# Mixer: each token projected once, and its half for the next token moved down one row by DMA

### What is the reference?

```python
proj = u @ w_in.T                       # z, x, B, C, dt, A, trap, angles
def step(carry, inp):
    sr, si, px = carry                  # px: x of the token before
    alpha = jnp.exp(A_t * dt_t)[:, :, None, None]
    beta = ((1.0 - tr_t) * dt_t)[:, :, None, None] * alpha
    gamma = (tr_t * dt_t)[:, :, None, None]
    base = bt[:, None, None, :] * (px[..., None] * beta + xt[..., None] * gamma)
    ...
    return ((sr, si, xt), y)
```

### What does the change do?

Each sequence is projected once. Two sequences share a bank: `tokens` now has a pair q (0 or 1) and fills one bank with both. VectorE multiplies the bank with beta of the next token into `xnext`, and with gamma into `w_tok`. SyncE moves `xnext` down one partition into `prev` by two transfers from SBUF to SBUF, of rows 0 to 111 and 112 to 126 (2 KB a row); row 0 of `prev` stays zero. GpSimd adds `prev` to `w_tok` in one operation of 128x512 per pair. The beta shares are moved up one partition once, by one more transfer, before the first product. The order of SyncE's and GpSimd's work around it changes too. The features and the skip term read the same input as before, without its zero column.

```diff
-        shares = sb("shares", [P, NSEQ, 2, HEADS])
-        gamma, beta = shares[:, :, 0, :], shares[:, :, 1, :]
+        shares = sb("shares", [P, 2, NSEQ, HEADS])
+        gamma, beta = shares[:, 0], sb("beta", [P, NSEQ, HEADS])
...
-        xhl = sb("xhl", [P, 2, 2, GS, P + 1], F32R)
+        xhl = sb("xhl", [P, 2, 2, GS, P], F32R)
+        prev = sb("prev", [P, 2, D_INNER])
...
-        xg = sb("xg", [P, 2, 2, D_INNER])
-        w_tok = sb("w_tok", [P, 2, D_INNER])
+        w_tok = sb("w_tok", [P, GS, D_INNER])
+        xnext = sb("xnext", [P, 2, D_INNER])
...
+            sp.wait_ge(s_share, 6)
+            sp.dma_start(shares[0:P - 1, 1], beta[1:P]).then_inc(s_later, 16)
             sp.wait_ge(s_stored, 32)
+            for loaded in s_prev:
+                loaded.prime(sp)
+
+            def load_prev(g, q):
+                sp.wait_ge(s_xg.sem, s_xg.at(g, 2 * q))
+                sp.sem_inc(sp_passed, 1)
+                sp.wait_ge(s_w.sem, s_w.at(g, q - 1))
+                for rows_of in (slice(0, 112), slice(112, P - 1)):
+                    sp.dma_start(prev[rows_of.start + 1:rows_of.stop + 1, :, :], xnext[rows_of, :, :]).then_inc(s_prev[q].sem, 16)
 
             def group(g, par, left):
                 sp.wait_ge(s_res.sem, s_res.at(g - 2, 0))
                 sp.dma_start(xres[par][:, :, :], d["x"].rearrange("(b t) d -> t b d", t=P)[:, bass.ds(g * GS, GS), :])\
                     .then_inc(s_x.sem[par], 16)
                 if left:
-                    for b in range(GS):
+                    load_row(sp, g + 1, 0)
+                load_prev(g, 1)
+                if left:
+                    for b in range(1, GS):
                         load_row(sp, g + 1, b)
+                    load_prev(g + 1, 0)
...
+            load_prev(0, 0)
...
-            def inputs_of(g, b):
-
-                pool.wait_ge(s_xg.sem, s_xg.at(g, b))
-                pool.wait_ge(s_y.sem, s_y.at(g, b - 2))
-                pool.tensor_tensor(w_tok[:, b % 2, :], xg[:, b % 2, 0, :], xg[:, b % 2, 1, :], ALU.add).then_inc(s_w.sem, 1)
+            def inputs_of(g, q):
+
+                pool.wait_ge(s_xg.sem, s_xg.at(g, 2 * q + 1))
+                pool.wait_ge(s_prev[q].sem, s_prev[q].at(g))
+                w = w_tok[:, 2 * q:2 * q + 2, :]
+                pool.tensor_tensor(w, w, prev[:, :, :], ALU.add).then_inc(s_w.sem, 1)
 
             def normalise(g):
 
...
                     steps_of(pool, g + 2)
                 if not left:
                     part_third(pool, a, 0, 1)
-                inputs_of(g, 2)
-                if left:
-                    for b in range(GS - 1):
+                if left:
+                    causal(pool, g + 1, 0)
+                inputs_of(g, 1)
+                if left:
+                    for b in range(1, GS):
                         causal(pool, g + 1, b)
                 else:
                     part_third(pool, a, 0, 0)
-                inputs_of(g, 3)
-                if left:
-                    causal(pool, g + 1, GS - 1)
+                if left:
                     if left == 1:
                         pool.memset(a.first[1][:, :, :].bitcast(F32), TWO_ONES).then_inc(a.ones, 1)
-                    for b in range(2):
-                        inputs_of(g + 1, b)
+                    inputs_of(g + 1, 0)
...
-            def inputs_of(g, b):
-
-                dve.wait_ge(s_xx.sem, s_xx.at(g, b))
-                dve.wait_ge(s_w.sem, s_w.at(g, b - 2))
-                dve.tensor_tensor(xg[:, b % 2, :, :].rearrange("p s (h e) -> p (s h) e", h=HEADS),
-                                  (PX0, PX1)[b % 2][:, :].rearrange("p (s h e) -> p (s h) e", s=2, h=HEADS),
-                                  bc(shares[:, bass.ds(g * GS + b, 1), :, :].rearrange("p o s h -> p (o s h)")[:, :, None],
-                                     [P, 2 * HEADS, HD]), ALU.mult).then_inc(s_xg.sem, 1)
+            def inputs_of(g, q):
+
+                dve.wait_ge(s_xx.sem, s_xx.at(g, q))
+                dve.wait_ge(s_prev[1 - q].sem, s_prev[1 - q].at(g - 1 + q))
+                for s, dst in ((1, xnext[:, :, :]), (0, w_tok[:, 2 * q:2 * q + 2, :])):
+                    if s == 0:
+                        dve.wait_ge(s_y.sem, s_y.at(g - 1, 2 * q + 1))
+                    dve.tensor_tensor(dst.rearrange("p b (h e) -> p (b h) e", h=HEADS),
+                                      (PX0, PX1)[q][:, :].rearrange("p (b h e) -> p (b h) e", b=2, h=HEADS),
+                                      bc(shares[:, s, bass.ds(g * GS + 2 * q, 2), :].rearrange("p b h -> p (b h)")[:, :, None],
+                                         [P, 2 * HEADS, HD]), ALU.mult).then_inc(s_xg.sem, 1)
 
             def group(g, par, left):
                 if left:
                     split_lo(dve, g + 1, 1 - par)
                 for b in range(GS):
-                    if b:
-                        inputs_of(g, b)
+                    if b == 1:
+                        inputs_of(g, 1)
...
-            dve.wait_ge(s_share, 6)
+            dve.wait_ge(s_later, 16)
...
-            def tokens(g, par, b):
-
-                bank = (PX0, PX1)[b % 2]
-                pe.wait_ge(s_xg.sem, s_xg.at(g, b - 2))
-                if b == 1:
+            def tokens(g, par, q):
+
+                bank = (PX0, PX1)[q]
+                pe.wait_ge(s_xg.sem, s_xg.at(g - 1, 2 * q + 1))
+                if q == 1:
                     pe.wait_ge(s_res.sem, s_res.at(g - 1, 0))
-                for shift in range(2):
+                for b in range(2):
                     for n, (a, v) in enumerate(((0, 0), (0, 1), (1, 0))):
-                        mm = pe.matmul(bank[:, shift * D_INNER:(shift + 1) * D_INNER], xhl[:, par, a, b, 1 - shift:P + 1 - shift],
+                        mm = pe.matmul(bank[:, b * D_INNER:(b + 1) * D_INNER], xhl[:, par, a, 2 * q + b, :],
                                        w_x[:, v, :], start=(n == 0), stop=(n == 2))
                 mm.then_inc(s_xx.sem, 1)
...
-                pe.wait_ge(s_w.sem, s_w.at(g, b))
+                pe.wait_ge(s_w.sem, s_w.at(g, b // 2))
                 for h in range(HEADS):
                     mm = pe.matmul((PY0, PY1)[h // 2][64 * (h % 2):64 * (h % 2) + 64, b * P:(b + 1) * P],
-                                   w_tok[:, b % 2, h * HD:(h + 1) * HD], mix[:, b % 2, h, :],
+                                   w_tok[:, b, h * HD:(h + 1) * HD], mix[:, b % 2, h, :],
...
-                    tokens(g, par, b)
+                    if b == 1:
+                        tokens(g, par, 1)
                     scores(g, par, b)
                     back(g, b - 1)
```

More of the change, by code:

```diff
@@ L354, in mixer @@
         rows = sb("rows", [P, GS, HEADS, P])
-        s_xx = sem("x_mm", GS)
+        s_xx = sem("x_mm", 2)
         s_g = sem("g_mm", 2 * GS)
         s_exp = sem("expo_ready", GS * HEADS)
-        s_xg, s_w = sem("xg_ready", GS), sem("w_ready", GS)
+        s_xg, s_w = sem("xg_ready", 4), sem("w_ready", 2)
+        s_prev = [sem(f"prev_loaded{q}", 1, 32) for q in range(2)]
+        sp_passed = ctx.enter_context(nc.semaphore("mixer_sp_passed"))
+        s_later = ctx.enter_context(nc.semaphore("later_shares"))
         s_mix = sem("mix_ready", GS)
@@ L362, in mixer @@
         c_rot = sb("c_rot", [P, 2, 2, GT])
-        s_zero = ctx.enter_context(nc.semaphore("x_zero_columns"))
         act_passed = ctx.enter_context(nc.semaphore("mixer_act_passed"))
@@ L385, in split_hi @@
             act.sem_inc(act_passed, 1)
-            act.activation(xhl[:, par, 0, :, 1:], xT[:, bass.ds(g * GS, GS), :], ACT.Copy).then_inc(s_hi.sem, 1)
+            act.activation(xhl[:, par, 0], xT[:, bass.ds(g * GS, GS), :], ACT.Copy).then_inc(s_hi.sem, 1)
         def steps_of(pool, g):
@@ L406, in split_lo @@
             dve.wait_ge(s_hi.sem, s_hi.at(g))
-            dve.tensor_tensor(xhl[:, par, 1, :, 1:], xT[:, bass.ds(g * GS, GS), :], xhl[:, par, 0, :, 1:].bitcast(F32),
+            dve.tensor_tensor(xhl[:, par, 1], xT[:, bass.ds(g * GS, GS), :], xhl[:, par, 0].bitcast(F32),
                               ALU.subtract)\
@@ L431, in features @@
                 for n, (i, v) in enumerate(((0, 0), (0, 1), (1, 0))):
-                    mm = pe.matmul(bank[0:m, :], w[:, i, :], xhl[:, par, v, :, 1:], start=(n == 0), stop=(n == 2))
+                    mm = pe.matmul(bank[0:m, :], w[:, i, :], xhl[:, par, v], start=(n == 0), stop=(n == 2))
                 mm.then_inc(s_feat.sem, 1)
@@ L595, in _ @@
                 theta(pe, 0)
-                pe.wait_ge(s_zero, 1)
                 features(pe, 0, 0, (0, 1))
@@ L634, in _ @@
                     s.prime(dve)
-                dve.memset(xhl[:, :, :, :, 0:1].bitcast(F32), 0.0).then_inc(s_zero, 1)
+                dve.memset(prev[0:1, :, :], 0.0)
+                dve.memset(shares[:, 1], 0.0)
                 for h in range(2):
@@ L828, in group @@
                     part_third(pool, a, 1, 1)
+            coefficients(pool, 1)
+            betas(pool, 1)
             for b in range(2):
```

(7 more changed lines are left out.)

### What does the profiler show before the change?

How to read it: one execution, slowest core, us unless ns; L and a number is a source line. 1 busy time by engine, 2 the same in 40 slices (tenths; PEclk the granted TensorE clock), 3 DMA queues, 4 the chain that set the end, 5 groups by cost and what they waited for, 6 DMA issues and landing times. The chain is left out here.

```text
span 608.5 us, 17983 instructions
## 1 busy us (share of the span) xinstructions
PE 558.7 (92%) x6440; PEld 468.2 (77%) x6440; DVE 439.0 (72%) x1079; ACT 279.9 (46%) x548; POOL 229.0 (38%) x289
## 2 busy tenths in 40 slices
PE   5769999999999769999999997986999999999994
PEld 5648888888888547787787886775888888888883
DVE  2856777867787587676788786563877977977963
ACT  2366656665675226455565554452333333333220
POOL 2234346535644675143534536733031131131122
PEclk9979999999999958998999999998999999999998
DMA  7123122212210672644544546005175275274260
GB/s 233 39 92 101 39 71 69 65 55 69 69 54 16 173 212 75 182 129 123 162 135 141 146 116 189 7 7 132 45 174 115 62 173 117 60 172 109 53 156 18
DMA packets 52562, 63.21 MB, mean 104 GB/s; under 512 B 6208, under 2 KB 32480, under 8 KB 52496
## 3 DMA queue, kind: packets, MB, share of 16 engines
q1 hardware_dynamic: 50320, 59.35, 36.0%
q0 software_dynamic: 704, 1.92, 1.2%
q10 hardware_dynamic: 1472, 1.05, 0.8%
HBM read 49.26 MB, written 11.21 MB: 99 GB/s over the span
## 5 line engine op out<-in xcount | busy, mean ns | idle before, releaser
L1318 DVE TENSOR_REDUCE nmax<-bank 128x4 f32<-128x512 f32 x112 | 72.0, 684 | 26.4 <-PE bank L1468 25.1
L1222 ACT ACTIVATE prob<-bank 128x512 f32<-128x512 f32 x128 | 69.4, 594 | 45.1 <-PE bank L1468 38.4
L2000 PE MATMUL bank<-xT_hl_c,w_up 128*128 128x512 f32 x288 | 85.5, 420 | 3.3 <-ACTq L67 3.3
L1917 ACT ACTIVATE sg<-bank 128x512 f32<-128x512 f32 x72 | 43.1, 598 | 93.3 <-PE bank L2000 88.4
L2011 PEld LDWEIGHTS bank<-w_down,hid 128*128 128x128 f32 x576 | 73.9, 191 | 9.8 <-DVE hid L1957 4.2
L2011 PE MATMUL bank<-w_down,hid 128*128 128x128 f32 x576 | 76.3, 276 | 1.6 <-DVE hid L1957 1.3
L1458 PE MATMUL bank<-neg_i,mask 64*128 64x256 bf16 x512 | 52.6, 285 | 15.7 <-issue 3.9
L2000 PEld LDWEIGHTS bank<-xT_hl_c,w_up 128*128 128x128 f32 x288 | 49.7, 192 | 10.1 <-issue 3.4
L799 POOL TENSOR_TENSOR w_tok<-xg 128x256 f32<-128x256 f32 x32 | 23.8, 744 | 84.8 <-DVE xg L871 84.7
L1957 DVE TENSOR_TENSOR hid<-gu,share 128x512 f32<-128x512 f32 x64 | 47.8, 747 | 4.7 <-DMA share<-cw_scratch 2.5
L1953 DVE TENSOR_TENSOR gu<-sg,bank_pair 128x512 f32<-128x512 f32 x48 | 32.8, 683 | 21.8 <-ACT sg L1917 15.0
(11 more groups left out here) (214 smaller groups left out, 1200.6 us busy)
## 6 DMA issues: line engine op xcount, KB each, us to landing
share<-cw_scratch SPq DMA_DIRECT2D x64, 256.0 KB, 5.5
rows<-sum_rows_scratch SPq DMA_DIRECT2D x32, 256.0 KB, 3.2
k_stack<-k_scratch SPq DMA_DIRECT2D x32, 128.0 KB, 2.7
q_stack<-q_scratch SPq DMA_DIRECT2D x32, 128.0 KB, 2.8
k_scratch<-k_part SPq DMA_DIRECT2D x16, 192.0 KB, 2.3
q_scratch<-q_part SPq DMA_DIRECT2D x16, 192.0 KB, 2.5
x<-xT_in SPq DMA_DIRECT2D x8, 256.0 KB, 7.5
mask<-mask_in SPq DMA_DIRECT2D x8, 256.0 KB, 3.1
```

What stands on the lines that cost most here:

```text
L1222: act.activation(prob[:, b % 2, ORDER[n], :, :], (TT0, TT1)[n % 2][:, :], ACT.Exp, scale=XD ** -0.5)\
L1318: dve.tensor_reduce(nmax[:, b, 4 * u:4 * u + 4], (SS0, SS1)[n % 2][:, :].rearrange("p (i k) -> p i k", i=4), AX_X, ALU.max, negate=True).t ...
L1917: act.activation(sg[:, k, :], GG[k][:, :], ACT.Silu).then_inc(a_s.sem, 1)
L2000: mm = pe.matmul(bank[:, :], w_up[:, which, a, c, :], xT_hl[par][:, v, :], start=(n == 0), stop=(n == 2))
```

### How fast was the old version?

| | before |
|---|---|
| median of 3 runs | 610.33 us (605.98 to 610.93) |
| profiled execution | 610.24 us, span 608.5 us |
| TensorE (PE), share busy | 558.7 us, 92% |
| VectorE (DVE) | 439.0 us, 72% |
| ScalarE (ACT) | 279.9 us, 46% |
| GpSimd (POOL) | 229.0 us, 38% |
| the mixer's pipelined groups | from about 44 to 200 us |
| first product of a group (`xg`) in two successive groups | 84.83 and 106.09 us |

### What happened to the run time?

About level: a run takes 0.41% less time than it did.

The changed kernel takes 606.35 us (median of 20 runs, 603.18 to 612.64), the kernel before 609.5 us (median of 20, 605.98 to 611.42). The ratio is 0.9959 with a 95% interval of 0.9940 to 0.9978: a gain of 0.2 to 0.6%, where some 1.4% had been forecast.

The account below looks back on a forecast made before the run. The prediction took TensorE to bound the mixer. It counted 1.2 us gained in each of 7 groups and 1 us in the last, about 9 us in all, giving 601.5 us, range 596.5 to 609.0.

Parts of the forecast that it names:

- TensorE sets the pace, and what leaves its stream can be gained: In the mixer, TensorE is busy for all 20.00 us of the 20 us window, so work removed from it can be gained.
- Two sets of 0.87 us go, 1.74 us a group: Token projections on TensorE: four sets of six matmuls per group become two, taking 1.74 us off the group's 21.3 us.
- The chain beside TensorE does not get shorter, which keeps back a part: Angles, sine and rotation keep their length, so the set dropped ahead of `c_rot` returns only about 0.35 us.
- The detour should fit, 4.8 us are left for the move: Move by DMA for every pair: some 4.8 us left after product and sum, against 3.2 us for a 256 KB load.
- a gain of 1.2 us a group: Net gain counted for each of 7 mixer groups, after the part kept back by the rotation's chain.
- A sum of 1.04 us, and 0.1 us a group for GpSimd's full queue: On GpSimd, each 128x512 sum takes 1.04 us; its nearly full queue at the second pair costs perhaps 0.1 us a group.
- 1 us in the last group: Gain counted for the mixer's last group, on top of the gain in the 7 others: 1 us.
- The strongest way to the other side: the moves land after 7 us: Moves across partitions land after 7 us instead of 3: two waits of some 2 us per group, 630 us; slower by over 1%: 0.10.

### Why was the prediction wrong?

The change was forecast to gain 8.8 us and gained 3.15. A step here is the time from one group's gating product `y` on VectorE to the next; the first five lie in the loop.

Main cause: in the changed kernel GpSimd's first sum of a group (there is one for each of its two pairs of sequences) starts when the move has landed, 6.4 to 6.5 us after `y` instead of 3.55, and there it runs into VectorE instructions that work on SBUF alone. `split_lo`, which makes the low part of the next group's input, took 1.44 to 1.48 instead of 0.69 us in every second loop group, the rounding of the angles 1.18 instead of 0.68 in the others, and both lie on the path to TensorE's next work. With the first sum of each group cut to 2 elements, and the moves kept, the five loop steps fell from 20.6 and 21.5 us to 20.1 and 20.7 and all seven steps together by 3.45 us; the kernel took 601.35 us, 0.9903 of the kernel before, against 0.9959 for the change. With the full sum run at once, without the moves, the steps were the same. So 3.45 us of the 5.7 that are missing are this meeting; most of the rest is GpSimd's queue and a gain per matmul that was counted too high.

Point by point, each step of the prediction in short and then what became of it:

- *TensorE sets the pace, and what leaves its stream can be gained.* Right for the kernel before (busy for 20.00 of 20 us), but with little to spare: the chain of angles, sine and rotation, whose last product is `c_rot`, ended at 117.98, only 0.3 us before the middle of the matmuls from 117.47 on that want it. In the other kind of group TensorE's weight loads already waited for it:

```profile
97.30 0.54 PEld L432 LDWEIGHTS bank<-xhl,w_feat 128*96 128x96 f32 x3 [0.17 <-DVE c_rot L852]
```

- *Two sets of 0.87 us go, 1.74 us a group.* Over-sized. 0.87 us is the busy time of a set to its modelled end; in the changed kernel's trace the weight loads of the one set left begin at 102.96 and those of the next work at 103.66, and in the kernel before the distance was the same (103.10 to 103.81), 0.71 us. So 1.42 us went. The last step, in which nothing is prepared for a following group, bears that out: with VectorE's second product moved behind the mix it took 16.27 us instead of 17.71, 1.44 less.
- *The chain beside TensorE does not get shorter, which keeps back a part.* The mechanism was right: of the set dropped ahead of `c_rot`, 0.35 us was to come back, and with both sums made small the matmuls that want `c_rot` started 14.63 us after `y` instead of about 14.92, 0.29 earlier. But in the changed kernel the chain became longer, `c_rot` ending 15.07 us after `y` instead of 14.60.
- *The detour should fit, 4.8 us are left for the move.* Right as said: the transfer of 224 KB landed in 2.5 us, and in the loop TensorE never waited for the first pair's sum. This is the step that failed all the same, because it asked only whether the sum would be ready, and not what else would be running when it ran. The meeting, put at nothing, cost 0.49 us in one kind of loop step and 0.77 in the other, of a gain of 1.2 us a group that had been counted.
- *A sum of 1.04 us, and 0.1 us a group for GpSimd's full queue.* Both too small. The sum of two full SBUF operands took 1.27 us; the 1.04 came from an operation of the same shape that has a broadcast operand. The queue, with the second sum in it, cost 0.39 us in one kind of group and 0.25 in the other, by the kernel with both sums made small against the one with only the first.
- *1 us in the last group.* The last step gained 1.22 us and the one before it 1.04. The five loop steps together lost 0.37, so the mixer's steps gained 1.89 us of the 2.6 between the two profiled spans; the rest lies in equal parts ahead of the first `y` and behind the last (0.34 and 0.37 us), where this change was not followed.
- *The strongest way to the other side: the moves land after 7 us.* It did not happen: they landed after 2.5 us.

The books of a loop step, in us. The first row is two sets of 0.71 us, the last but one is what remains, and the others are differences between the mean steps of two kernels:

| | steps 1, 3, 5 | steps 2, 4 |
|---|---|---|
| matmuls taken out | -1.42 | -1.42 |
| sum and VectorE meet (first sum made small, against changed) | +0.49 | +0.77 |
| GpSimd's queue (both small, against first small) | +0.39 | +0.25 |
| the rest, not isolated by a run | +0.51 | +0.63 |
| measured, after against before | -0.03 | +0.23 |

Most of the rest is the chain of the rotation. With both sums out of the way the weight loads of the second half of the plain features still stood idle for 0.63 us before `c_rot` was there, and of the set removed ahead of it 0.29 us came back instead of 0.71, which is 0.42 of the 0.51 in the first column. The sixth step of the changed kernel agrees: there the sine starts 1.16 us earlier than in steps 1, 3 and 5, and the step gained 1.04 us. No run shortened the chain by itself, and the last 0.1 us is open.

That VectorE's second product, which stands ahead of the second sequence's mix, took the gain of the loop steps is ruled out: with it moved behind the mix the wait for the mix halved, the loop steps stayed within 0.05 us, and the kernel took 604.17 us, a ratio of 0.9954 against the 0.9959 of the change. Only the last two steps became shorter, by 0.46 and 0.22 us.

The Trainium skill, page "SBUF — State Buffer", section "Who interferes with whom", says that VectorE and GpSimd share one pair of SBUF ports as an exclusive lock: an instruction of VectorE with two SBUF inputs meets a GpSimd one that reads SBUF, as does a `tensor_scalar` in a two-port mode, and the second to issue blocks until the first is done. The traces agree in both orders. Where the sum started first (88.15, 1.28 us, so until 89.43), `split_lo` ended at 89.99, 0.56 us behind it; where `split_lo` was first (109.56 to 110.25), the sum took 1.70 us instead of 1.27, until 111.41, and the rounding, a `tensor_scalar` that had started at 110.77, ended 0.54 us behind it. The same section leaves VectorE instructions with at most one SBUF input, outside the two-port modes, out of the lock. The residual add (one operand in PSUM, 0.69 us) and the statistics (one input, 0.87 us) bear that out: they kept these durations beside a full sum in the kernel without the moves.

### What carries over to other kernels?

When a change moves an instruction of GpSimd in time, list what VectorE does in the new place, and whether it reads two operands from SBUF or is a long SBUF-to-SBUF operation: a slack that is long enough for the data can still be the wrong place. Before counting work taken off a saturated engine as gain, find how far behind it the next chain is; here it was 0.3 us or less, and of 1.42 us removed only 0.8 to 0.9 came through even with both sums out of the way. Price removed matmuls by the distance between the starts of their neighbours and not by their busy time, and test the largest wait by moving what causes it before believing it. No run kept the whole computation and avoided the meeting, so what a cure would bring is not shown.

### What did the runs show of the hardware?

- A transfer of 112 rows of 2 KB from SBUF to SBUF, one partition down, landed in 2.5 us. Between 100 and 112 us the one of 15 rows (30 KB) landed in 2.2 us, and loads of 256 KB in 3.0 us.
- GpSimd's fp32 add of 128x512 took 1.27 us with two full operands; its subtraction and its product of the same shape with one operand broadcast took 1.04. The add of 128x2 took 0.20 us, but 0.57 where it started beside `split_lo`: even two elements waited for it.
- The meetings of VectorE and GpSimd made an instruction of VectorE up to 0.79 us longer (`split_lo` 1.48 instead of 0.69) and the sum 0.43 us longer (1.70 instead of 1.27). Neither is put down to the other engine as a wait: it shows only in the durations.
